# Second MLP quantisation: whole numbers by VectorE's 16-bit write, copied to bf16 by ScalarE in all chunks

### What does this kernel compute?

```python
x = x + tanh(g_xattn[0]) * xattn(layernorm(x), ctx_1024, ctx_1024, Wq, bq, Wk, bk, Wv, bv, Wo)   # 16 heads of 64
x = x + tanh(g_ffn[0]) * ffn(layernorm(x), w1, conv_w, conv_b, w2)       # x: (8, 512, 512)

def act_quant(x):
    scale = 127.0 / jnp.clip(jnp.max(jnp.abs(x), axis=-1, keepdims=True), 1e-05)
    return jnp.clip(jnp.round(x * scale), -128, 127) / scale
def bit_linear(x, w):            # w rounded to -1, 0, 1 times its mean magnitude
    return einsum('bsd,hd->bsh', act_quant(x), weight_quant(w))
def ffn(x, w1, conv_w, conv_b, w2):
    h = bit_linear(x, w1)                        # 512 -> 2048
    h = silu(depthwise_conv1d(h) + conv_b)       # 3 taps along the sequence
    return bit_linear(h, w2)                     # 2048 -> 512; its act_quant is the second quantisation
```

### Which lines change?

VectorE's scaling of each chunk writes into a new tile of 16-bit integers, `act_whole`, and the conversion on that write does the rounding. ScalarE copies every chunk from it to the bf16 tile `act_q`. GpSimd has no part in the stage, and VectorE's own rounding of two chunks is gone; TensorE waits on one counter for all chunks. The new tile takes 16 KB of each partition, and the tiles allocated after it lie that much higher.

```diff
+            act_whole = sb("act_whole", [P, FC, S], WHOLE, mlp)    # WHOLE = int16
...
-            for f in range(DVE_ROUNDS, FC):
-                pool.wait_ge(act_scaled, f + 1)
-                pool.tensor_scalar(act_out[:, f], act_out[:, f], 1.0, ROUND, ALU.mult, ALU.add).then_inc(act_rounded, 1)
...
-            for f in range(DVE_ROUNDS, FC):
-                act.wait_ge(act_rounded, f + 1 - DVE_ROUNDS)
-                act.activation(act_q[:, f], act_out[:, f], ACT.Copy, bias=-ROUND).then_inc(act_q_done, 1)
+            for f in range(FC):
+                act.wait_ge(act_rounded, f + 1)
+                act.copy(act_q[:, f], act_whole[:, f]).then_inc(act_q_done, 1)
...
             for f in range(FC):
-                dve.tensor_tensor(act_out[:, f], act_out[:, f], misc, ALU.mult).then_inc(act_scaled, 1)
-                if f < DVE_ROUNDS:
-                    wait_apart(dve, act_scaled, f + 1)
-                    dve.tensor_scalar(act_q[:, f], act_out[:, f], ROUND, ROUND, ALU.add, ALU.subtract).then_inc(act_q_first, 1)
-            dve.wait_ge(act_q_done, FC - DVE_ROUNDS)
+                dve.tensor_tensor(act_whole[:, f], act_out[:, f], misc, ALU.mult).then_inc(act_rounded, 1)
+            dve.wait_ge(act_q_done, FC)
...
             for f in range(FC - LAST_CHUNKS):
-                if f < DVE_ROUNDS:
-                    pe.wait_ge(act_q_first, f + 1)
-                else:
-                    pe.wait_ge(act_q_done, f + 1 - DVE_ROUNDS)
+                pe.wait_ge(act_q_done, f + 1)
                 for t in range(TC):
                     down(f, t)
...
-            pe.wait_ge(act_q_done, FC - DVE_ROUNDS)
+            pe.wait_ge(act_q_done, FC)
```

More of the change, by code:

```diff
@@ L22 @@
 FP8 = mybir.dt.float8e4
+WHOLE = mybir.dt.int16
 AX_X = mybir.AxisListType.X
@@ L154 @@
 END_WARM = 0, 4, 3, 4, 5, 4
-DVE_ROUNDS = 2
 def weighed_at(u):
@@ L282, in gated_cross_attention_block @@
         max_turned, down_inv_done, down_spread = (sem(n) for n in ("max_turned", "down_inv_done", "down_spread"))
-        act_scaled, act_rounded, act_q_first, act_q_done, down_done, out_done = (
-            sem(n) for n in ("act_scaled", "act_rounded", "act_q_first", "act_q_done", "down_done", "out_done"))
+        act_rounded, act_q_done, down_done, out_done = (sem(n) for n in ("act_rounded", "act_q_done", "down_done", "out_done"))
         tile_step = [sem("tile_step0"), sem("tile_step1")]
```

### Where does the old version spend its time?

The page is one execution under the profiler, slowest core; times in us unless marked ns, Lnnn a source line. Parts: engine busy times, 40 slices in busy tenths (PEclk is TensorE's granted clock), DMA queues, the critical chain, the costliest instruction groups (busy, mean ns, idle before and its releaser), DMA issues.

```text
span 257.2 us, 4344 instructions; the slowest of 8 cores (255.9 to 257.2 us)
## 1 busy us (share of the span) xinstructions
PE 237.9 (93%) x1440; PEld 184.6 (72%) x1440; DVE 205.4 (80%) x361; ACT 194.0 (75%) x402; POOL 147.6 (57%) x179
## 2 busy tenths in 40 slices
PE   8989989999999999999999998998998778968795
PEld 8868877788798778788788786897886534448241
DVE  0873698889888896979797989878776789998954
ACT  1283788978979967978978888688767599991570
POOL 0265408745446856756976847969544276761660
PEclk9999999999999999999999999999999999999999
DMA  6996445666526852424333100769100000000004
GB/s 151 283 285 217 79 156 134 184 216 169 199 83 131 279 164 48 127 76 120 112 104 119 41 0 3 200 251 329 41 0 1 3 0 0 0 3 0 1 3 163
DMA packets 14071, 28.75 MB, mean 112 GB/s; under 512 B 1632, under 2 KB 1760, under 8 KB 13536
## 3 DMA queue, kind: packets, MB, share of 16 engines
q1 hardware_dynamic: 14048, 28.47, 37.2%
HBM read 27.41 MB, written 1.05 MB: 111 GB/s over the span
## 4 chain that ended last, share of the span: by engine, by line
PE 61%; DVE 18%; ACT 10%; issue 4%; DMA 3%; POOL 3%; SPq 1%; DVEq 0%; ACTq 0%
PE banks L1137 14%; PE banks L1286 9%; PE banks L1208 7%; PE banks L1130 7%; PE banks L1199 6%; PE banks L1425 5%; PE banks L1268 4%; PE banks L1269 4%; DMA ct_raw<-in_ctx_t 3%; DVE conv L1064 3%; DVE chunk_max L1073 3%; DVE banks L1059 3%; ACT probs L601 2%; PE banks L1234 1%; POOL conv L533 1%
## 5 line engine op out<-in xcount | busy, mean ns | idle before, releaser
L473 POOL TENSOR_SCALAR probs<-probs,inv_sum 128x512 f32<-128x512 f32 x60 | 41.3, 703 | 52.1 <-DVE inv_sum L872 52.1
L601 ACT ACTIVATE probs<-banks,neg_max 128x512 f32<-128x512 f32 x60 | 40.9, 695 | 7.0 <-DVE neg_max L867 6.9
L879 DVE TENSOR_TENSOR ptL<-banks,ptH 128x512 fp32r<-128x512 f32 x62 | 39.7, 682 | 2.4 <-ACT ptH L615 1.8
L615 ACT CAST ptH<-banks 128x512 fp32r<-128x512 f32 x62 | 33.5, 591 | 10.5 <-PE banks L1208 10.3
L867 DVE TENSOR_REDUCE neg_max<-banks 128x2 f32<-128x1024 f32 x32 | 38.6, 1216 | 2.8 <-PE banks L1199 2.8
L1208 PE MATMUL banks<-consts,probs 128*128 128x128 f32 x240 | 31.7, 274 | 1.1 <-DVE ptL L879 1.1
L1208 PEld LDWEIGHTS banks<-consts,probs 128*128 128x128 f32 x240 | 27.5, 141 | 5.7 <-issue 2.6
L533 POOL TENSOR_TENSOR conv<-conv,left_tap 128x511 f32<-128x511 f32 x15 | 19.0, 1270 | 12.7 <-DVE conv L1064 12.7
L1130 PE MATMUL banks<-wVH,acts 128*128 128x256 f32 x128 | 23.7, 286 | 0.4 <-DVE w_inv L894 0.4
L1268 PE MATMUL banks<-ptH,vHL 128*128 128x512 f32 x56 | 22.7, 406 | 0.2 <-ACT ptH L615 0.2
L1269 PE MATMUL banks<-ptL,vHL 128*128 128x512 f32 x56 | 22.0, 393 | 0.0
(11 more groups left out here) (170 smaller groups left out, 611.4 us busy)
## 6 DMA issues: line engine op xcount, KB each, us to landing
prep<-in_w SPq DMA_DIRECT2D x48, 256.0 KB, 3.4
stage<-in_wk SPq DMA_DIRECT2D x8, 256.0 KB, 4.7
stage<-in_wq SPq DMA_DIRECT2D x8, 256.0 KB, 4.5
stage<-in_wv SPq DMA_DIRECT2D x8, 256.0 KB, 4.7
stage<-in_wo SPq DMA_DIRECT2D x8, 256.0 KB, 5.3
act_out<-in_w SPq DMA_DIRECT2D x2, 1024.0 KB, 8.2
act_q<-in_w SPq DMA_DIRECT2D x2, 1024.0 KB, 9.0
x_sb<-in_x SPq DMA_DIRECT2D x2, 512.0 KB, 6.4
```

Of the source, the lines that this page charges most:

```text
L473: pool.tensor_scalar(tile, tile, inv_sum[:, u % 2, q:q + 1], 1.0, ALU.mult, ALU.mult).then_inc(probs_done, 1)
L601: act.activation(probs_tile(u, q), scores[:, u % 2, q], ACT.Exp, bias=neg_max[:, u % 2, q:q + 1], accum_out=row_sum[:, u % 2, q:q + 1]).th ...
L615: act.copy(pt_tile(ptH, u, q), turned[:, q]).then_inc(pt_high, 1)
L879: dve.tensor_tensor(pt_tile(ptL, u, q), turned[:, q], pt_tile(ptH, u, q).bitcast(F32), ALU.subtract).then_inc(pt_low, 1)
```

### What were the times without the change?

| | |
|---|---|
| measured time, median of 3 runs | 260.14 us (259.75 to 260.47) |
| profiled execution: its own time | 258.94 us |
| profiled execution: span of the slowest core | 257.2 us (the cores: 255.9 to 257.2) |
| mean granted TensorE clock of the cores | 0.985 to 0.999 |
| busy in the span: TensorE, VectorE, ScalarE, GpSimd | 93%, 80%, 75%, 57% |

### What was expected?

It took TensorE's 64 gapless matmuls of the second product, and their opening, to set the end: holes of 0.41 and 0.93 us closed, less a 0.14 us later start, save 1.2 us, giving 258.95 us, range 258.4 to 259.7.

### Did it help?

New time over old: 0.994, so faster.

| | before | after |
|---|---|---|
| measured time, median of 6 runs each | 260.43 us (259.75 to 260.95) | 258.29 us (258.15 to 258.81) |
| ratio, with its 95% interval | | 0.994 (0.992 to 0.9961) |
| profiled execution: own time, slowest span | 258.94, 257.2 us | 258.81, 257.0 us |

The kernel became faster by 0.6% (0.4 to 0.8%); the quotient of the two medians alone is 0.992. The two profiled executions hardly differ in their whole time; the stage of the change differs clearly, and it has to be compared by itself.

What follows compares the result with a forecast made beforehand.

Steps and rivals of the forecast that it cites:

- TensorE sets the end once it runs: Second product: TensorE's 64 matmuls bound the end once gapless, 0.219 us each, 0.88 us a chunk.
- the quantisation's throughput costs nothing: Quantisation before the second product: VectorE and ScalarE each deliver a chunk every 0.60 us against TensorE's 0.88, so only its opening costs.
- The sum: Opening of the second product: holes of 0.41 and 0.93 us closed, start 0.14 us later, 1.2 us less.
- the 16-bit write and the copy from 16 bits cost what the 32-bit forms do: VectorE's scaling and ScalarE's copy: assumed unchanged in cost by 16 bits, ScalarE's copy taken as 0.64 us.
- The prediction's way to a slower kernel: Quantisation: 16-bit write or read, say 1.0 us a chunk, paces TensorE; about 262 us; slower by over 0.3%: chance 0.04.
- GpSimd's work lay off the path but for its one latency: Quantisation: GpSimd's 14 operations lie off the path; beyond the 1.2 us sum, dropping them brings nothing more.
- the prediction's own ground: Whole kernel before the change: 260.14 us, a median of three executions, the base for the forecast of 258.95 us.
- the scatter: Whole kernel's measured time: forecast 258.95 us, range 258.4 to 259.7, from a fixed median of three executions.

### Why was the prediction right, and where its range was short?

The main cause: in the kernel before, TensorE had two holes at the opening of the second product, because VectorE rounded the first two chunks itself ahead of scaling the next ones, and the third chunk then had to pass GpSimd and ScalarE. The change closes both holes and starts TensorE 0.11 us later. From the first scaling to the last bank's gain the kernel took 16.67 us before and 15.42 after, 1.25 us less, on every core, and the matmuls behind the opening ran at 0.219 us each in both.

- That TensorE sets the end once it runs, and that the quantisation's throughput costs nothing, held. VectorE and ScalarE deliver a chunk every 0.60 us, and TensorE takes 0.88. But 0.88 is not the limit: the last 16 matmuls wait for all 16 chunks at once. The last copy ended at 239.14 + 9.57 = 248.71 us on the slowest core, and TensorE came to that wait after 48 matmuls, at about 239.81 + 48 x 0.219 = 250.32, only 1.6 us later. By that, as an estimate, a pace over (250.32 - 239.77) / 15 = 0.70 us a chunk would already have made TensorE wait. Its 64 matmuls now stand in one piece of 14.00 us. From the first start to the last that is (13.99 - 0.379) / 63 = 0.216 us a matmul, at a granted clock of 1.00. The Trainium skill's page "TensorE: Matmul & The Clock Gate", section "Wait — 56ns, not 53.3ns?", gives 215.7 ns from start to start for 512 columns on the full clock; by that the trace agrees, and no gap is left between the matmuls of this piece.
- The sum was a hole of 0.41 us after the first chunk, one of 0.93 after the second, and a start 0.14 later: 1.2 us. Measured: 1.25, with a start 0.11 later.
- The parts were shown one by one. With VectorE's two roundings dropped and GpSimd's pass kept, the stretch took 16.14 us, 0.53 less. With GpSimd's pass dropped and the two roundings kept, it took 15.95 us, 0.72 less. Together 0.53 + 0.72 = 1.25 us, the whole change. So neither is the cause alone, and over a third of the gain needs no 16-bit tile at all.
- That the 16-bit write and the copy from 16 bits cost what the 32-bit forms do was an assumption. It held: 0.603 us a chunk against 0.604 for VectorE, 0.598 against 0.599 for ScalarE. The Trainium skill's page "VectorE: DVE Perf Modes", section "What auto-detection actually checks", lets VectorE take its mode of packed elements, the fastest for an operation with two source tensors, only if every tensor is 16-bit, with step 1. The sources are 32-bit here, and the trace agrees: the narrower write brought nothing. The prediction's way to a slower kernel, a 16-bit write or read of over 0.88 us a chunk, did not come about. Its price was too small as well: with the last chunk at 255.0 us, 16 matmuls (3.50 us) would still follow, so the last gain would start at about 258.5 and not at 254.0, 4.5 us later and not some 2, for about 264.6 us and not 262 (an estimate from the same rows).
- That GpSimd's work lay off the path but for its one latency held. With GpSimd given 12 operations of the old kind beside the whole change, the stretch was 15.42 us all the same, and the time 0.9951 of that before (0.9916 to 0.9985). Nor is a gain from the moved tiles seen: with the new tile allocated and unused, the ratio was 1.001 (0.9966 to 1.0055), the mean span of all cores 0.04 us higher, and the stretch 16.67 or 16.68 us.
- The step that missed is the scatter. The predicted time was 258.95 us, with a range from 258.4; the first comparison gave 258.29, just below the range, and 260.43 for the kernel before, 2.1 us more. On the prediction's own ground of 260.14 us that comparison's ratio of 0.994 would be 258.6, inside it. A second comparison of the same two kernels gave 259.08 against 259.97, a ratio of 0.9966 (0.9946 to 0.9985), and the interval of the first (0.992 to 0.9961) holds 1 - 1.25 / 260.4 = 0.9952 as well as the second does. The mean span of all cores fell by 1.10 us in the second. The prediction took the median of three executions as a fixed ground and left 0.55 us below its sum; but each time is the slowest of 8 cores, and which core is delayed upstream, and by how much, changes from one execution to the next: the slowest core of the changed kernel stood 0.86 us above the mean of all cores in the first comparison and 1.35 in the second. The likelier size is 1.25 us, or 0.5%.

### What carries over to other kernels?

When one engine has the longest work of a stage and the stages ahead of it deliver faster, count what delays its first pieces, not how busy the others are: here the first three chunks held the whole gain, and the other 13 cost nothing. Look also for a wait on all pieces together, for it sets a tighter limit on the producers' pace than the consumer's time for one piece does (here 0.70 us in place of 0.88, by the estimate above). Let the producer go straight on to the next piece; a step of 0.43 us put into its first two turns to start the consumer sooner (by 0.11 us against the changed kernel, by 0.84 us against the pass through GpSimd and ScalarE) left a hole behind each, and without it there was none; with that pass kept, dropping the step still gained 0.53 us. A format conversion on a write that is made anyway can take the place of an engine's whole pass, and is worth that pass's latency once (0.72 us here).

### What did the runs show of the hardware that was not expected?

TensorE's clock can drop late on some cores and not on others, and that is a part of what decides which core is the slowest. From 229 to 232 us core 2 of the kernel before was granted 0.50 (1.2 GHz), after a stretch in which TensorE was busy for 0.76 of 3 us; core 4 stayed at 1.00. After the change core 1 was granted 0.72 and 0.71 from 229 to 235 us, though it had been busy for 1.90 of the 3 us ahead. Cores 5 and 7 dropped as well (0.72 and 0.68 from 229 to 232 us), and the three began the first scaling at 238.19 to 238.42 us, the other five at 235.72 to 237.64. Yet core 4, at 1.00, was the slowest before, so delays further upstream count too; what they are is not shown. In the first comparison's six executions of the changed kernel, the 18 core spans with a mean granted clock under 0.9895 averaged 256.22 us, the 10 at 0.9975 or above 255.17, and the 20 between 255.55. A change of 0.5% is therefore not seen in two profiled executions (258.94 and 258.81 us), while the stretch that it acts on repeats within 0.01 us over all 8 cores.
